# Carrying the residual with the sorted rows: a plain indirect store in place of an accumulating one

## The edit

`first_layer` no longer stores `x1` to `out`, and the semaphore `kept` is gone. Rows of `y_sorted` grow from 144 to 272 elements: `x1` stands behind the token number. One DMA at the start of the second block copies `x1` from `xs` into `y_all`, from which the rows are sent. In `experts`, the second norm of a group writes over `z1`; a new VectorE operation per group, 11 steps behind the group's last tile, adds the carried `x1` and writes `wz`, which is now a ring of three groups in place of eight tiles. The scatter waits for the whole group and stores plainly.

```diff
 first_layer:
-            act.wait_ge(S["x1_ok"], B1)
-            act.dma_start(out[LAST * L1:B1 * L1, :].rearrange("(p c) d -> p c d", p=P),
-                          x_all[:, 2 * LAST:2 * B1, :]).then_inc(kept, 16)
...
-                sp.dma_start(out[b * L1:(b + 1) * L1, :].rearrange("(p c) d -> p c d", p=P),
-                             x_all[:, 2 * b:2 * b + 2, :]).then_inc(kept, 16)
...
-            sp.wait_ge(kept, 16 * B1)
...
-YROW = P + 16
+X1_AT = P + 16
+YROW = X1_AT + P
 second_attention:
-                G.memset(y_all[:, :, P:], 0.0).then_inc(S["ids_ok"], 1)
+                G.memset(y_all[:, :, P:X1_AT], 0.0).then_inc(S["ids_ok"], 1)
...
                 pool.wait_ge(S["slots_ok"], k + 1)
+                pool.wait_ge(S["x1_in"], 16)
...
         def _(sp):
+            sp.dma_start(y_all[:, :, X1_AT:], xs[:, :, :]).then_inc(S["x1_in"], 16)
             sp.wait_ge(S["zeros_ok"], 1)
...
-WRING = 8
+WRING = 3
 experts:
-        wz = sb("wz", [P, WRING, P])
+        wz = sb("wz", [P, WRING, 4, P])
...
+        def put_to(g):
+            return 16 * sum(SIZES[g % WRING:g + 1:WRING])
+
-        STEPS = NS + 11
+        STEPS = NS + 12
...
+            def add_x1(g):
+                n = SIZES[g]
+                dve.wait_ge(S["n2_ok"], ends(g))
+                if g >= WRING:
+                    dve.wait_ge(puts[g % WRING], put_to(g - WRING))
+                V.tensor_tensor(wz[:, g % WRING, 0:n, :], z1[:, g % 2, 0:n, :],
+                                ys[:, FIRST[g] % RING:FIRST[g] % RING + n, X1_AT:], ALU.add).then_inc(S["w_ok"], 1)
+
             for t in range(STEPS):
                 if t < NS:
                     relu(t)
+                if (g := at(t, 11)) is not None:
+                    add_x1(g)
                 if (g := at(t, 4)) is not None:
                     scales(0, g)
...
             def second_norm(g, ks):
+                act.wait_ge(S["rs1"], g + 1)
+                act.wait_ge(S["z2_step"], g + 1)
                 for k in ks:
-                    n = FIRST[g] + k
-                    act.wait_ge(S["rs1"], g + 1)
-                    if n >= WRING:
-                        act.wait_ge(S[f"put{n % WRING}"], 16 * (n // WRING))
-                    apply(1, g, k, wz[:, n % WRING, :], z2[:, g % 2, k, :]).then_inc(S["w_ok"], 1)
+                    apply(1, g, k, z1[:, g % 2, k, :], z2[:, g % 2, k, :]).then_inc(S["n2_ok"], 1)
...
             def put(t):
-                pool.wait_ge(S["w_ok"], t + 1)
+                g = group(t)
+                pool.wait_ge(S["w_ok"], g + 1)
                 G.indirect_dma_start(out, bass.IndirectOffsetOnAxis(ids[:, t % RING, P:P + 1], 0),
-                                     wz[:, t % WRING, :], None, compute_op=ALU.add
-                                     ).then_inc(S[f"put{t % WRING}"], 16)
-
-            pool.wait_ge(kept, 16 * B1)
+                                     wz[:, g % WRING, t - FIRST[g], :], None).then_inc(puts[g % WRING], 16)
```

More of the change, by code:

```diff
@@ L29, in count, with first_layer @@
     return max(value, 0) if isinstance(value, int) else value
-def first_layer(nc, x, w_qkv, b_qkv, w_o, b_o, ident, identh, minus_half, xs, out, kept, loads2, loaded2, w, loads,
+def first_layer(nc, x, w_qkv, b_qkv, w_o, b_o, ident, identh, minus_half, xs, loads2, loaded2, w, loads,
                 loaded):
@@ L675, in x1_over @@
                              x_all[:, 2 * b:2 * b + 2, :].rearrange("p c d -> p (c d)")).then_inc(S["stored"], 16)
-            def x1_out(b):
-                sp.dma_start(out[b * L1:(b + 1) * L1, :].rearrange("(p c) d -> p c d", p=P),
-                             x_all[:, 2 * b:2 * b + 2, :]).then_inc(kept, 16)
             def iteration(i):
@@ L686, in iteration @@
                     x1_over(i - 3)
-                    x1_out(i - 3)
                 if fits(i, 1):
@@ L818, in second_attention @@
                  "rd_ok", "pn_ok", "pt_full", "pt_ok", "al_full", "att_ok", "lg_ok", "yst", "yagg", "ystep",
-                 "yln_step", "sd_ok", "late_step", "y_ok", "ids_ok"]
+                 "yln_step", "sd_ok", "late_step", "y_ok", "ids_ok", "x1_in"]
         S = {n: ctx.enter_context(nc.semaphore("l2_" + n)) for n in names}
@@ L1375, in expert_weights, with experts @@
     return t, loads
-def experts(nc, w, ident, kept, sorting, sent, padded, y_sorted, out):
+def experts(nc, w, ident, sorting, sent, padded, y_sorted, out, puts):
     with ExitStack() as ctx:
@@ L1404, in experts @@
         names = ["consts", "t_full", "yT_ok", "own_ok", "h_full", "h_ok", "o_full", "z0_ok", "st0", "st1", "mv0",
-                 "mv1", "sd0", "sd1", "inv0", "inv1", "rs0", "rs1", "z1_ok", "z2_step", "z2_ok", "w_ok"]
-        names += [f"ys{r}" for r in range(RING)] + [f"put{r}" for r in range(WRING)]
+                 "mv1", "sd0", "sd1", "inv0", "inv1", "rs0", "rs1", "z1_ok", "z2_step", "z2_ok", "n2_ok", "w_ok"]
+        names += [f"ys{r}" for r in range(RING)]
         S = {n: ctx.enter_context(nc.semaphore("ex_" + n)) for n in names}
@@ L1512, in scales @@
                 if g >= 2:
-                    dve.wait_ge(S["w_ok" if kind else "z1_ok"], ends(g - 2))
+                    dve.wait_ge(S["n2_ok" if kind else "z1_ok"], ends(g - 2))
                 V.reciprocal(rs[kind][:, s, 0:n], sd[kind][:, 0:n]).then_inc(S[f"inv{kind}"], 1)
@@ L1523, in affine @@
                 if g >= 2:
-                    dve.wait_ge(S["w_ok"], ends(g - 2))
+                    dve.wait_ge(S["n2_ok"], ends(g - 2))
                 V.tensor_tensor(z2[:, g % 2, 0:n, :], z1[:, g % 2, 0:n, :],
@@ L1587, in first_norm @@
                 if g >= 2:
-                    act.wait_ge(S["z2_step"], g - 1)
+                    act.wait_ge(S["w_ok"], g - 1)
                 for k in range(SIZES[g]):
@@ L1642, in _ @@
                 if t >= RING:
-                    before = t - RING
-                    sp.wait_ge(S[f"put{before % WRING}"], 16 * (before // WRING + 1))
+                    before = group(t - RING)
+                    sp.wait_ge(puts[before % WRING], put_to(before))
                 sp.dma_start(ys[:, t % RING, :], y_sorted[bass.ds(r, P), :]).then_inc(S[f"ys{t % RING}"], 16)
-            for r in range(WRING):
-                sp.wait_ge(S[f"put{r}"], 16 * len(range(r, NS, WRING)))
+            for g in range(GROUPS - WRING, GROUPS):
+                sp.wait_ge(puts[g % WRING], put_to(g))
 def build_program(nc, a, out):
@@ L1656, in build_program @@
         y_sorted = nc.dram_tensor("y_sorted", (LAST_ROW, YROW), F32).ap()
-        kept = ctx.enter_context(nc.semaphore("kept"))
+        puts = [ctx.enter_context(nc.semaphore(f"put{r}")) for r in range(WRING)]
         loaded2 = ctx.enter_context(nc.semaphore("loaded2"))
@@ L1662, in build_program @@
         w, loads = expert_weights(nc, ctx, [a[k] for k in ("W1", "b1", "W2", "b2", "g2", "be2")])
-        first_layer(nc, a["x"], a["w_qkv"], a["b_qkv"], a["w_o"], a["b_o"], ident, identh, minus_half, xs, out,
-                    kept, loads2, loaded2, w, loads, loaded)
+        first_layer(nc, a["x"], a["w_qkv"], a["b_qkv"], a["w_o"], a["b_o"], ident, identh, minus_half, xs,
+                    loads2, loaded2, w, loads, loaded)
         y_all = ctx.enter_context(nc.sbuf_tensor("y_all", [P, NT, YROW], F32))
@@ L1680, in build_program @@
                          pad_i, padded)
-        experts(nc, w, ident, kept, sorting, sent, padded, y_sorted, out)
+        experts(nc, w, ident, sorting, sent, padded, y_sorted, out, puts)
 def kernel(L0_attn_x, L0_attn_w_qkv, L0_attn_b_qkv, L0_attn_w_o, L0_attn_b_o, L0_ffn_Wqkv, L0_ffn_bqkv, L0_ffn_Wo,
```

## What the kernel has to compute

```python
# layer 1 (16 heads)
x = x + _layernorm(_L0_attn_ref(_layernorm(x), w_qkv, b_qkv, w_o, b_o))   # this x is "x1" below
# layer 2
x = x + _layernorm(_L0_ffn_ref(_layernorm(x), ...))

def _L0_ffn_ref(x, ...):
    y = _layer_norm(x + _mha(x, Wqkv, bqkv, Wo, bo), g1, be1)
    z = _layer_norm(y + _moe(y, Wg, W1, b1, W2, b2), g2, be2)
    return z

def _moe(x, Wg, W1, b1, W2, b2):          # x has 4096 tokens of 128
    idx = jnp.argmax(xf @ Wg.T, axis=-1)
    for e in range(8):
        m = (idx == e)[:, None].astype(xf.dtype)
        h = jax.nn.relu(xf @ W1[e] + b1[e])      # 128 -> 512
        out = out + m * (h @ W2[e] + b2[e])      # 512 -> 128
```

## The kernel as it stood

| | us |
|---|---|
| median of 3 runs | 626.78 |
| the runs | 620.87, 626.78, 627.47 |
| span of the profiled execution | 624.8 |
| VectorE busy in it | 448.6 (72%) |
| TensorE matmul busy | 524.8 (84%) |
| ScalarE busy | 358.2 (57%) |
| GpSimd busy | 314.3 (50%) |

### Profiler output for the unedited kernel

How to read it: one execution, slowest core, us unless ns; L and a number is a source line. 1 busy time by engine, 2 the same in 40 slices (tenths; PEclk the granted TensorE clock), 3 DMA queues, 4 the chain that set the end, 5 groups by cost and what they waited for, 6 DMA issues and landing times. The chain is left out here.

```text
span 624.8 us, 15886 instructions
## 1 busy us (share of the span) xinstructions
PE 524.8 (84%) x5168; PEld 383.2 (61%) x5168; DVE 448.6 (72%) x1274; ACT 358.2 (57%) x969; POOL 314.3 (50%) x523
## 2 busy tenths in 40 slices
PE   2899999999999999999972899999957249999910
PEld 2576666666666565666641677677736249999910
DVE  2255878888888888888842789998685626888860
ACT  1214567676676656677560688876653025767760
POOL 5140244433445567422133638887884610477776
PEclk9999999999999988999995899997775559999965
DMA  4300523111011100101111000000001122244333
GB/s 98 87 2 2 170 71 38 24 23 20 19 20 19 21 19 3 20 19 20 20 36 34 35 2 2 2 3 10 20 31 38 59 77 68 34 60 64 32 33 31
DMA packets 38099, 21.62 MB, mean 35 GB/s; under 512 B 13433, under 2 KB 36353, under 8 KB 38018
## 3 DMA queue, kind: packets, MB, share of 16 engines
q1 hardware_dynamic: 18544, 10.65, 7.6%
q0 software_dynamic: 6640, 4.92, 5.6%
q10 hardware_dynamic: 12834, 5.04, 3.2%
HBM read 10.11 MB, written 8.12 MB: 29 GB/s over the span
## 5 line engine op out<-in xcount | busy, mean ns | idle before, releaser
L331 DVE TENSOR_REDUCE nmax<-psA 128x2 f32<-128x512 f32 x256 | 164.9, 685 | 63.7 <-PE psA L209 63.1
L493 ACT ACTIVATE pr<-psB 128x512 f32<-128x512 f32 x250 | 136.0, 595 | 95.1 <-PE psB L226 94.9
L209 PE MATMUL psA<-km,qp 24*128 24x256 f32 x768 | 128.9, 432 | 2.2 <-DVE nmax L331 1.7
L226 PE MATMUL psB<-q,km 26*128 26x256 f32 (+1 forms) x752 | 112.6, 416 | 0.2 <-DMA q<-mT 0.2
L209 PEld LDWEIGHTS psA<-km,qp 24*128 24x128 f32 x768 | 81.2, 200 | 34.8 <-DVE nmax L331 22.6
L1627 POOL DMA_INDIRECT out<-wz,ys x39 | 63.3, 1624 | 53.0 <-ACT wz L1582 44.1
L586 POOL TENSOR_TENSOR km<-kraw,rows_of 128x768 f32<-128x768 f32 x16 | 23.5, 1467 | 122.7 <-ACT kraw L468 115.1
L226 PEld LDWEIGHTS psB<-q,km 26*128 26x128 f32 (+1 forms) x752 | 70.0, 191 | 1.3 <-DMA q<-mT 0.6
L240 PE MATMUL psO<-pr,v 128*32 128x256 f32 x1024 | 70.3, 393 | 0.1
L1180 ACT ACTIVATE prob<-psS,nbias 128x128 f32<-128x128 f32 x128 | 45.6, 386 | 7.0 <-DVE nbias L998 7.0
L240 PEld LDWEIGHTS psO<-pr,v 128*32 128x32 f32 x1024 | 27.2, 111 | 33.8 <-issue 22.5
(11 more groups left out here) (201 smaller groups left out, 1113.5 us busy)
## 6 DMA issues: line engine op xcount, KB each, us to landing
q<-mT SPq DMA_DIRECT2D x256, 1.0 KB
ys<-y_sorted SPq DMA_DIRECT2D x39, 72.0 KB, 1.9
e_w<-W ACTq DMA_DIRECT2D x1, 2048.0 KB
e_w<-W ACTq DMA_DIRECT2D x4, 512.0 KB
xs<-x_all SPq DMA_DIRECT2D x16, 128.0 KB
out<-x_all SPq DMA_DIRECT2D x15, 128.0 KB, 3.8
x_all<-x SPq DMA_DIRECT2D x1, 1536.0 KB, 8.9
out<-wz,ys POOLq DMA_INDIRECT x39, 3.3
```

What stands on the lines that cost most here:

```text
L209: last = T.matmul(psA[:, (16 * b + n) % 3, c * L1:(c + 1) * L1], query_part(b, h, depth, c), keys(b, h, depth, slice(0, L1)), start=True, ...
L226: last = T.matmul(bank_of(b, h)[:, c * L1:(c + 1) * L1], keys(b, h, depth, slice(c * P, (c + 1) * P)), queries(b, h, depth, slice(0, L1)), ...
L331: V.tensor_reduce(nmax[:, b % 2, hf, :, at], psA[:, (16 * b + n) % 3, :].rearrange("p (c m) -> p c m", c=2), AX.X, ALU.max, negate=True).t ...
L493: A.activation(pr[:, h % PRING, :, :].rearrange("p c l -> p (c l)"), bank_of(b, h), ACT.Exp, scale=SCALE1).then_inc(S["b_free"], 1)
```

## On the chip

Slower: a run takes 0.89% more time than it did.

The changed kernel takes 631.72 us (median of 4, 630.48 to 632.08) against 626.19 us for the kernel before (median of 4, 620.87 to 627.47): a ratio of 1.0089, 95% interval 1.0054 to 1.0125 (the ratios, here and below, are taken over all the runs and differ a little from the quotients of the medians). It is about 5.5 us slower.

The account below looks back on a forecast made before the run. Bound by TensorE (21.5 of 22 us) and VectorE (18.9) during matmuls, then GpSimd's scatters. The last norm moves 4.5 + 1 - 1.7, scatters end 1.6 us earlier; with faster landing and absorbed additions, gain 4: 622.5 us, range 612 to 631.

Parts of the forecast that it names:

- VectorE's additions while matmuls run: Experts block: eight of the eleven additions fall while matmuls run, 0.70 us each, charged nearly in full at 4.5 us.
- The wide rows: Wider rows and a longer clearing were to cost about 1 us at the second block's end.
- the first layer's dropped store: The first layer's last store to `out`, no longer made, was to give back about the 1 us of the wider rows.
- ScalarE's wait for the ring of results: Idle 1.66 us of ScalarE at 599.51, read as standing behind the ring; its end was to gain 1.7 us.
- The plain store: Scatters in the experts block: 1014 ns plain against 1624 accumulating, so one every 1.3 us instead of 1.87.
- four scatters: End of the kernel: after the last addition four scatters, 1.3 us apart, were to end at 619.5 us, before 621.1.
- The additions behind the matmuls: The three later additions, after the matmuls, where VectorE waits more, were to cost 1 us.
- A further 2.4 us: No particular place: plain stores may land faster and VectorE absorb part of the additions, taking 1.6 us to 4.

## Review

### Why the prediction was wrong

The prediction gave 622.5 us, a gain of 4 us; the kernel took 631.72 us against 626.19, a loss of 5.5. The main cause of the loss is the addition on VectorE. With that addition and ScalarE's wait for it left out (the output then lacks `x1`), the changed kernel took 623.07 us against 625.31 for the kernel before, a gain of 0.45%, where the whole change lost 0.89%; the tile loop, from the third tile's ReLU to the last, went from 86.1 us back to the 79.7 of the kernel before. With the same additions done by GpSimd the loop took 79.8 us. So in the loop it is not the work but its place in VectorE's queue that costs. On GpSimd it costs time elsewhere: from the last ReLU to the end 27.9 us, against 24.8 without the addition, and that kernel, 626.94 us against 625.31, is no gain either.

Most of the additions' cost had been forecast. Where the forecast failed is seen stretch by stretch. It put nothing ahead of the third ReLU, +4.5 us in the loop, -0.7 from there to the last group's final norm (additions +1, a shorter wait of ScalarE -1.7), -5.4 from that norm to the end, and -2.4 in no particular place: -4.0 in all. The traces show +3.3, +6.4, +1.5 and -5.4: +5.8, counted from the last residual sum of the first layer.

Point by point:

- **VectorE's additions while matmuls run, put at 4.5 us: right in size.** They cost 4.7 us in the run with a third slot of `z1`, nearly the sum of their durations, 4.8. VectorE was 86% busy there before the change, and its idle time was short gaps ahead of the ReLUs. Each full group's addition, of 0.68 us, delayed the next ReLU by about 0.6; the first, of 0.28 us, delayed none in that run, and two steps lost a further 0.35 each.
- **A new wait, not in the prediction: 1.7 us.** The second norm writes over `z1`, which makes ScalarE's first norm of a group wait for the addition two groups back. At the first full group that addition, in its fixed place in VectorE's order, comes after the norm that needs the slot: ScalarE stood 1.74 us and the loop lost 1.70. With a third slot of `z1` the step between these two ReLUs fell from 4.67 us to 2.97, as it had been.
- **The wide rows, put at 1 us and given back by the first layer's dropped store: wrong on both sides.** Widening the rows alone cost 2.6 us by the medians (627.95 against 625.31) and 2.8 in the trace, all of it ahead of the third ReLU. The clearing of the padding rows grew from 1.90 us to 3.50 and held VectorE up for as long, near the second block's start and not at its end, and the first tile load came 1.0 us later after the last row was sent. Nothing came back from the store: from the first layer's last residual to the second block's first statistics it took 9.0 us before and after. In the whole change this stretch grew by 3.3 us; 1.1 of that lies behind the first tile load, where TensorE's granted clock rose later than in the kernel before (from 513 to 514 us it was still 0.50, where it had been 1.00).
- **ScalarE's wait for the ring of results, put at 1.7 us of gain: it did not exist.** The prediction read 1.66 us of ScalarE's idle time, without a named releaser, as a wait for an old scatter. With a plain store alone, and scatters 0.6 us shorter, the gap was 1.65 us. The operation that ends it is a square root, which needs VectorE's statistics.
- **The plain store, put at 1.3 us a scatter: right, but not the picture of the end.** A scatter came every 1.26 us, and with the accumulation alone taken off (and `x1` missing), the kernel before took 619.04 us against 625.31. From the last group's final scale operation on VectorE to the end, the changed kernel needs 11.93 us instead of 17.35. But not four scatters stood at the end: eight did. Four take 5.0 us, and the last two groups' additions end 4.4 us apart, so the last group's scatters queue behind those of the group before. With the plain store alone, where no scatter waits for its whole group, the last seven ran without a pause too. That the -5.4 us came out as forecast is in part luck: the last group's addition was done 2.4 us after its norm began and not 3, which made up for most of the queue's 0.9.
- **The additions behind the matmuls, put at 1 us: 1.5 us** from the last ReLU to the last scale operation.
- **A further 2.4 us, for faster landing and room on VectorE: nothing supported it.** VectorE's additions cost nearly their full length, and from the end of the last scatter's issue to the end of the span it takes 3.5 us where it took 3.6.

The steps that failed are therefore the widened rows, put at nothing on balance (+3.3 us); the wait that the reuse of `z1` brought, not seen (+1.7); a gap taken for a wait that the change would remove (1.7 us of gain that did not come); and a gain of 2.4 us that no row supported. The price of the additions was 0.2 us off in the loop and 0.5 behind it.

### What to carry to other kernels

An accumulating store needs no instruction for its addition, yet here it cost its issuing engine 0.6 us for each scatter of 128 rows. Moving that addition onto an engine which runs in order and is 86% busy in the loop's period cost nearly the addition's full duration each time. Moved to GpSimd it left the loop alone, but delayed the scatters that wait for it, and no version that still adds `x1` was faster than the kernel before. When a buffer is reused as the target of a later stage, list who waits for whom by step number at the start of the pipeline too, where group sizes are uneven. An idle stretch without a named releaser is not evidence for the wait that one would like to remove: look at which operation ends it and what that operation needs. When rows grow, look also for what else grows with them, such as the clearing of a table, and for who stands beside it.

### What the runs showed of the hardware

- Accumulating costs an indirect scatter of 128 rows of 512 bytes 0.6 us of GpSimd's time (1564 ns against 958, medians) and 1.1 us to landing (3.3 against 2.2 us). GpSimd's DMA queue moved 6,640 packets with it and 2,272 without, for the same 4.92 MB: 112 packets more for each of 39 scatters.
- A GpSimd clearing held VectorE's work on other tiles for its whole length: in the changed kernel two scalings that take 0.60 us together took 3.56 beside a clearing of 3.50, and in the kernel before 1.96 beside one of 1.90. The Trainium skill states in "SBUF — State Buffer", section "SBUF: two separate sides", that GpSimd and some VectorE operations take a shared port pair by an exclusive lock, for a whole instruction. The trace agrees: the scalings ended 0.15 us after the clearing (they began at 344.54 us and the clearing at 344.45).
- The same addition of 128x512 numbers took 0.68 us on VectorE and 1.27 on GpSimd.
